# Last value projection in two halves of columns, other spacing of weight loads, a third gather buffer, and part of the key norm inside the query stage

**Trace summary.** How to read it: one execution, slowest core, us unless ns; L and a number is a source line. 1 busy time by engine, 2 the same in 40 slices (tenths; PEclk the granted TensorE clock), 3 DMA queues, 4 the chain that set the end, 5 groups by cost and what they waited for, 6 DMA issues and landing times.

```text
span 1820.7 us, 33556 instructions; the slowest of 8 cores (1784.6 to 1820.7 us)
## 1 busy us (share of the span) xinstructions
PE 1674.7 (92%) x13133; PEld 1031.5 (57%) x13135; DVE 1094.0 (60%) x2082; ACT 737.8 (41%) x1373; POOL 250.7 (14%) x447
## 2 busy tenths in 40 slices
PE   3789999999999999898999999999998777999994
PEld 1444444444656666543844555555554356999994
DVE  4858644344878865298633667667677779313324
ACT  3530000000323352288612566566567778232151
POOL 0000011011111112100200011011101001322224
PEclk9999999999999999998999999999999979999997
DMA  8996849589999975868763789999867156899954
GB/s 212 305 267 163 172 66 186 76 137 161 177 184 231 231 150 87 231 193 219 231 107 72 99 111 157 116 113 154 129 109 160 21 134 186 243 301 293 255 140 77
DMA packets 74007, 302.94 MB, mean 166 GB/s; under 512 B 11530, under 2 KB 14602, under 8 KB 68594
## 3 DMA queue, kind: packets, MB, share of 16 engines
q0 software_dynamic: 49216, 225.38, 65.6%
q1 hardware_dynamic: 24052, 74.48, 13.2%
q10 hardware_dynamic: 576, 0.86, 0.2%
HBM read 436.30 MB, written 89.13 MB: 289 GB/s over the span
## 4 chain that ended last, share of the span: by engine, by line
PE 47%; DVE 4%; ACT 4%; DMA 3%; issue 2%; POOL 0%; ACTq 0%; DVEq 0%; POOLq 0%
PE ps L2474 13%; PE ps L1943 12%; PE ps L1939 10%; PE ps L1661 3%; PE ps L1235 2%; ACT b_pb L2167 2%; DVE b_dsum L2292 2%; PE ps L2030 1%; PE ps L1845 1%; PE ps L2057 1%; DMA b_xg<-xn_rows,b_gx 1%; PE ps L2309 1%; DMA b_ring<-wb 1%; DMA out_own<-b_y,b_oi 1%; ACT b_xn L1783 1%
## 5 line engine op out<-in xcount | busy, mean ns | idle before, releaser
L866 PE MATMUL ps<-b_ring,b_xn 128*128 128x512 bf16 x1664 | 375.4, 384 | 7.1 <-DMA b_ring<-wu 6.6
L2167 ACT ACTIVATE b_pb<-ps,b_bz 128x384 bf16<-128x384 f32 x464 | 258.2, 578 | 187.2 <-PE ps L2030 143.4
L1235 PE MATMUL ps<-b_xn,b_ring 128*128 128x256 bf16 (+1 forms) x1536 | 271.5, 328 | 5.4 <-DMA b_ring<-wu 3.9
L866 PEld LDWEIGHTS ps<-b_ring,b_xn 128*128 128x128 bf16 x1664 | 162.0, 99 | 196.2 <-issue 10.0
L1939 PE MATMUL ps<-b_xn,b_ring 128*128 128x512 bf16 x1024 | 256.0, 382 | 0.7 <-DMA b_ring<-wu 0.7
L2292 DVE TENSOR_TENSOR b_dsum<-b_dsum,b_pb 128x384 f32<-128x384 f32 x368 | 204.4, 555 | 82.5 <-ACT b_pb L2167 71.5
L1943 PE MATMUL ps<-b_ring,b_xn 128*128 128x512 bf16 x1024 | 246.2, 379 | 0.0
L1235 PEld LDWEIGHTS ps<-b_xn,b_ring 128*128 128x128 bf16 x1536 | 148.2, 98 | 94.9 <-issue 8.2
L2539 DVE TENSOR_TENSOR b_x<-ps,b_x 128x384 f32<-128x384 f32 x128 | 71.3, 557 | 165.7 <-PE ps L2474 165.7
L2612 POOL DMA_DIRECT2D b_ring<-wu x161 | 86.6, 548 | 544.7 <-PE ps L1235 138.1
L1943 PEld LDWEIGHTS ps<-b_ring,b_xn 128*128 128x128 bf16 x1024 | 95.4, 98 | 85.4 <-issue 0.2
(11 more groups left out here) (212 smaller groups left out, 2164.0 us busy)
## 6 DMA issues: line engine op xcount, KB each, us to landing
b_ring<-wu POOLq DMA_DIRECT2D x161, 512.0 KB, 14.3
wb<-wu POOLq DMA_DIRECT2D x128, 512.0 KB, 11.8
b_ring<-wb POOLq DMA_DIRECT2D x128, 512.0 KB, 8.4
b_xb<-x_all SPq DMA_DIRECT2D x20, 1024.0 KB, 17.0
b_tab<-tabf SPq DMA_DIRECT2D x16, 768.0 KB, 13.0
b_tk<-tabk SPq DMA_DIRECT2D x40, 256.0 KB, 15.5
b_xp<-x_cols SPq DMA_DIRECT2D x24, 256.0 KB, 4.9
out_own<-b_xp SPq DMA_DIRECT2D x24, 256.0 KB, 6.1
```

The costliest lines, as they stand in the source:

```text
L866: i = pe.matmul(b.ps[n % 4][:], b.xn[:, ct, t * P:(t + 1) * P], w[:, (ct % 4) * 512:(ct % 4) * 512 + 512], start=(ct == 0), stop=(ct == CT ...
L1235: i = pe.matmul(ps[:, 0:cw], wt[:, ct * P:(ct + 1) * P], b.xn[:, ct, r.L * P + c0:r.L * P + c0 + cw], start=(ct == 0), stop=(ct == CT - 1))
L2167: act.activation(b.pb[ti % r.npb][:, 0:cw], b.ps[2 + ti % 2][:, 0:cw], AF.Exp, bias=b.bz[:, h % 2, k:k + 1]).then_inc(s["ex"], c.up("ex", ti))
```

**Starting point.**

| what | us |
|---|---|
| median of the timed runs (lowest, highest) | 2021.02 (1822.21, 2062.13) |
| the profiled execution | 1822.58 |
| its span, slowest core (7, odd) | 1820.7 |
| slowest even core (0) | 1818.9 |
| spans of cores 1 to 6 | 1809.9, 1789.2, 1814.4, 1786.0, 1784.6, 1797.0 |
| core 7: TensorE busy, share of the span | 92% |
| core 7: VectorE, ScalarE | 60%, 41% |

**Task.**

```python
xn = layernorm(x)                                   # x: (4, 2048, 2048)
s  = retention(xn, w_qkv, w_g) @ w_proj             # 16 heads of 128, decay mask, group norm, gate
# router: argmax of three; 0: xn + bias, 1: xn + low rank, 2: transformer layer
h  = layer_norm(xn) * ln1_scale + ln1_bias
q, k, v = h @ wq.T, h @ wk.T, h @ wv.T              # 16 heads of 128
ctx = softmax(causal(q @ k.T / sqrt(128))) @ v
y  = xn + ctx @ wo.T
y  = y + gelu(layer_norm(y) @ w_ff1.T) @ w_ff2.T
out = x + s * silu(choice of the three)
```

**Change tried.** There are four parts.

1. The values of heads 12 to 15 were one group of 512 columns, projected between the tiles of heads 8 to 11. Now columns 0 to 255 (heads 12, 13) are projected there, and columns 256 to 511 (heads 14, 15) between the tiles of heads 12 and 13, half of the row tiles in each.
2. The loads of quarter q of a later projection range, and of the first four query weights, wait for an earlier output: `q * OT // 8 - 1` in place of `(q * OT + 3) // 4 - 1`, with OT 10 or 6.
3. Odd cores gather routed rows into three buffers in place of two.
4. The last 24 (even cores) or 16 (odd cores) norm steps leave the projection stage and are done in the query stage, one after every second query eviction.

```diff
+    def values(self, g):
+        return (g, 0, 512) if g < 3 else (3, (g - 3) * 256, 256)
...
-            fv = [("FV", g, t) for t in range(split[h % 4], split[h % 4 + 1])] if g < 4 else []
+            at = split if g < 4 else [0, self.TT // 2, self.TT, self.TT, self.TT]
+            fv = [("FV", g, t) for t in range(at[h % 4], at[h % 4 + 1])]
...
-                        i = pe.matmul(ps[:], b.xn[:, ct, x[2] * P:(x[2] + 1) * P],
-                                      wt[:, (ct % 4) * 512:(ct % 4) * 512 + 512],
+                        wt = b.ring[self.slot(("FV", vg, ct // 4))]
+                        i = pe.matmul(ps[:, 0:vw], b.xn[:, ct, x[2] * P:(x[2] + 1) * P],
+                                      wt[:, (ct % 4) * 512 + v0:(ct % 4) * 512 + v0 + vw],
...
-                    n = (p - 1) * r.OT + (q * r.OT + 3) // 4 - 1
+                    n = (p - 1) * r.OT + q * r.OT // 8 - 1
                     pool.wait_ge(s["pj"], c.at("pj", n))
...
+        self.rows = 3 if left else 2
...
-        if st >= 2:
-            pool.wait_ge(s["pc"], c.at("pc", r.pidx[("TS", st - 2, 1)]))
+        if st >= r.rows:
+            pool.wait_ge(s["pc"], c.at("pc", r.pidx[("TS", st - r.rows, 1)]))
...
+    def norm_later(self):
+        return H * self.r.NR // 2
...
     def act_q(self, act):
+        todo = self.norm_steps()
+        k = len(todo) - self.norm_later()
         for n in range(H * r.NR):
...
             act.activation(b.q[:, h, c0:c0 + cw], b.ps[5 + n % 3][:, 0:cw], AF.Copy,
                            scale=float(P) ** -0.5).then_inc(s["qe"], c.up("qe", n))
+            if n >= 2 and n % 2 == 0:
+                self.act_norm(act, k, todo[k])
+                k += 1
+        self.act_norm(act, k, todo[k])
...
     def dve_q(self, dve):
...
             dve.tensor_tensor(b.q2[n % (QN + 2)][:, 0:cw], q, q, op=ALU.mult).then_inc(s["q2"], c.up("q2", n))
+            if n % 2 == 1:
+                x = later + n // 2
+                self.dve_norm(dve, x, todo[x])
```

More of the change, by code:

```diff
@@ L53 @@
 QN = 6
+XG = ["xg0", "xg1", "yo1", "yo2"]
 class Role:
@@ L202, in plan_ffn @@
         for m, x in enumerate(self.fpieces):
-            banks = (0, 1) if x[0] != "FV" and x[1] > self.late else (0, 1, 6)
+            last_heads = x[1] > self.late if x[0] != "FV" else x[1] == 4 and self.late < H
+            banks = (0, 1) if last_heads else (0, 1, 6)
             bank = next(k for k in ended if k in banks)
@@ L230, in plan_ffn @@
             big = [x for x in ph[h + 1] if x[0] in ("FK", "FV")]
-            wide = [self.all_ch[x[2]][1] if x[0] == "FK" else 512 for x in big for _ in range(4)]
+            wide = [self.all_ch[x[2]][1] if x[0] == "FK" else self.values(x[1])[2]
+                    for x in big for _ in range(4)]
             T = sum(wide)
@@ L390, in fv @@
                 add(("FV", g, q), U_FV + g * 4 + q, 9 + q if g % 2 else vs[q],
-                    ("fp", self.fidx[("FV", g, TT - 1)]))
+                    ("fp", self.fidx[("FV", g if g < 3 else 4, TT - 1)]))
         def fk(h):
@@ L467, in plan_units @@
             m = self.pidx[("R2", self.range_of[st])]
-            if st >= 2:
-                m = max(m, self.pidx[("TS", st - 2, 1)])
+            if st >= self.rows:
+                m = max(m, self.pidx[("TS", st - self.rows, 1)])
             ex.setdefault(after(m), []).append(("slot", st))
@@ L670, in __init__ @@
         self.xg = [m.new(f"xg{i}", [P, C], BF16) for i in range(2)]
+        self.xg += [m.new(f"xg{i}", [P, C], BF16) for i in range(2, r.rows)]
         m.top = z1
@@ L1278, in pe_s1 @@
                 st, hf = x[1], x[2]
-                pe.wait_ge(s["xg%d" % (st % 2)], c.at("xg%d" % (st % 2), st))
+                xg = XG[st % r.rows]
+                pe.wait_ge(s[xg], c.at(xg, ("g", st)))
                 for k in range(8):
                     i = pe.transpose(self.bf(m % 3)[:, k * P:(k + 1) * P],
-                                     b.xg[st % 2][:, (hf * 8 + k) * P:(hf * 8 + k + 1) * P], eye)
+                                     b.xg[st % r.rows][:, (hf * 8 + k) * P:(hf * 8 + k + 1) * P], eye)
             i.then_inc(s["pc"], c.up("pc", m))
@@ L1701, in act_s3 @@
             act.activation(b.so[n % 3][:], b.ps[n % 3][:], AF.Copy).then_inc(s["scp"], c.up("scp", n))
-        while k < len(todo):
+        while k < len(todo) - self.norm_later():
             self.act_norm(act, k, todo[k])
@@ L1747, in norm_shares @@
     def norm_shares(self):
-        todo, N = self.norm_steps(), 4 * self.r.OT
+        todo, N = self.norm_steps()[:-self.norm_later()], 4 * self.r.OT
         work = [x[3] + 200 for x in todo]
@@ L1873, in act_q @@
         r, b, s, c = self.r, self.b, self.s, self.c
+        todo = self.norm_steps()
+        k = len(todo) - self.norm_later()
         for n in range(H * r.NR):
-            h, k = divmod(n, r.NR)
-            _, _, c0, cw = r.ranges[k]
+            h, rg = divmod(n, r.NR)
+            _, _, c0, cw = r.ranges[rg]
             act.wait_ge(s["fq"], c.at("fq", n))
@@ L1893, in dve_q @@
             dve.memset(b.ps[2 + k][:], 0.0).then_inc(s["pz"], c.up("pz", ("q", k)))
+        todo = self.norm_steps()
+        later = len(todo) - self.norm_later()
         for n in range(H * r.NR):
@@ L1932, in pe_s4 @@
                 else:
+                    vg, v0, vw = r.values(x[1])
                     for q in range(4):
-                        w = ("FV", x[1], q)
+                        w = ("FV", vg, q)
                         pe.wait_ge(s[self.wsem(w)], c.at(self.wsem(w), w))
@@ L1941, in pe_s4 @@
                     else:
-                        wt = b.ring[self.slot(("FV", x[1], ct // 4))]
-                        i = pe.matmul(ps[:], b.xn[:, ct, x[2] * P:(x[2] + 1) * P],
-                                      wt[:, (ct % 4) * 512:(ct % 4) * 512 + 512],
+                        wt = b.ring[self.slot(("FV", vg, ct // 4))]
+                        i = pe.matmul(ps[:, 0:vw], b.xn[:, ct, x[2] * P:(x[2] + 1) * P],
+                                      wt[:, (ct % 4) * 512 + v0:(ct % 4) * 512 + v0 + vw],
                                       start=(ct == 0), stop=(ct == CT - 1))
@@ L2053, in pe_context @@
                 pe.wait_ge(s["cx"], c.at("cx", g - 2))
-            if k == 0 and h % 4 == 0:
-                pe.wait_ge(s["fve"], c.at("fve", r.fidx[("FV", h // 4, r.TT - 1)]))
+            if k == 0 and h in (0, 4, 8, 12, 14):
+                pe.wait_ge(s["fve"], c.at("fve", r.fidx[("FV", h // 4 + (h == 14), r.TT - 1)]))
         p = self.width(b.pb[ti % r.npb][:, 0:cw], k)
@@ L2238, in dve_s4 @@
                 g, t = x[1], x[2]
-                if g >= 2 and t == 0:
+                if g in (2, 3) and t == 0:
                     dve.wait_ge(s["fa"], c.at("fa", 4 * (g - 1) * r.TL - 1))
-                dve.tensor_copy(b.vg[g % 2][:, t, :], ps[:]).then_inc(s["fve"], c.up("fve", m))
+                vg, v0, vw = r.values(g)
+                dve.tensor_copy(b.vg[vg % 2][:, t, v0:v0 + vw], ps[:, 0:vw]
+                                ).then_inc(s["fve"], c.up("fve", m))
             elif x[0] == "KN":
@@ L2639, in pool_guard @@
             pool.wait_ge(s["fp"], c.at("fp", r.fidx[("FK", H - 1, len(r.all_ch) - 1)]))
-            pool.wait_ge(s["fp"], c.at("fp", r.fidx[("FV", 3, r.TT - 1)]))
+            pool.wait_ge(s["fp"], c.at("fp", r.fidx[("FV", 4, r.TT - 1)]))
         else:
@@ L2652, in pool_extra @@
         st = x[1]
-        g = "xg%d" % (st % 2)
+        g = XG[st % r.rows]
         pool.wait_ge(s["dve"], c.at("dve", ("ix", r.range_of[st])))
@@ L2658, in pool_extra @@
                 pool.wait_ge(s[row], c.at(row, r.TT - 1 - q))
-        if st >= 2:
-            pool.wait_ge(s["pc"], c.at("pc", r.pidx[("TS", st - 2, 1)]))
+        if st >= r.rows:
+            pool.wait_ge(s["pc"], c.at("pc", r.pidx[("TS", st - r.rows, 1)]))
         pool.indirect_dma_start(
-            out=b.xg[st % 2][:], out_offset=None, in_=d["xn_rows"][0:r.OWN, :],
+            out=b.xg[st % r.rows][:], out_offset=None, in_=d["xn_rows"][0:r.OWN, :],
             in_offset=bass.IndirectOffsetOnAxis(ap=b.gx[:, st:st + 1], axis=0)
-        ).then_inc(s[g], c.up(g, st, 16))
+        ).then_inc(s[g], c.up(g, ("g", st), 16))
     def pool_row(self, pool, st):
```

**After the run.** The edit cost 0.96% of the run time.

| what | before | after |
|---|---|---|
| median of the timed runs, us (lowest, highest) | 1829.50 (1818.13, 2062.13) | 1840.07 (1839.21, 1884.05) |
| the profiled execution, us | 1822.58 | 1840.04 |
| slowest even core, its span | 0: 1818.9 | 0: 1837.7 |
| slowest odd core, its span | 7: 1820.7 | 7: 1805.0 |
| spans of cores 1 to 6 | 1809.9, 1789.2, 1814.4, 1786.0, 1784.6, 1797.0 | 1794.9, 1817.4, 1792.6, 1829.8, 1786.0, 1826.0 |

The changed kernel took 1.0096 times as long as the one before, 95% interval 1.0053 to 1.0138: about 1% slower, where 1807 us were forecast.

What follows compares the result with a forecast made beforehand. Even cores, by core 0, were to end last: 1818.9 less 12 us net (9 to 10 projection, 4 heads, minus 1.5 norms) gives 1807; odd cores, less 36, 1785. Predicted 1807 us against 1822, range 1790 to 1818.

Steps and rivals of the forecast that it cites:

- Even cores, projection stage: Projection stage of core 0: loads five row tiles earlier hide 7.8 us idle and about 2 of clock, gaining 9 to 10.
- Even cores, heads: Late heads of even cores: half of the last values, put into heads 12 and 13, fills perhaps 4 us of gaps.
- Its way to a slower kernel: Norm steps ahead of query evictions hold TensorE up, 24 times 0.5 us; earlier weight loads crowd out row loads: 1832 us.
- the tail that the forecast had put at 1.5: Query stage of even cores: moved norms cost some 1.5 us, since the last one follows the last query.
- Odd cores, heads: Heads 12 and 13 of odd cores: value matmuls taken from full heads fill both heads' gaps, gaining 11 us.
- Odd cores, projection and queries: Core 7: 13 us from projection idle time and clock, about 5 after the tail from spreading ScalarE's norm steps.
- Odd cores, gathers: Gathers of core 7 leave 6.8 of 28 us idle at clock 0.88; a third buffer should save 7 us.
- Which core ends last: Even cores set the end at 1807 us; odd cores end at 1785, most of their gain not seen.

**Why the prediction was wrong.**

**The main cause of the loss: values of the last heads in halves keep four weight slots (buffers on the chip that hold loaded weights) busy until late, and GpSimd, which issues loads in one fixed order, stands behind them.** On core 0 it waited 49.00 us for the last value matmuls; the DMA share from 1225 to 1255 us fell from 0.97 to 0.02; then eleven loads of output-projection weights went out at once at 1257.42, in place of nine at 1220.83. The residual rows, which VectorE adds to the output projection's results and which were requested at 1272 us as before, had to share the DMA engines with that heap, and the slowest needed 39.5 us to land in place of 16.7. TensorE waited 22.4 us for the additions in the output projection, in place of 3.0, and the stage grew from 71.0 to 92.1 us. With the halves alone on the kernel before, the time was 1.0097 of it, as much as the whole change (1.0096); with everything but the halves it was 0.9994. With no part of the change but the same loads held back until 38 us before the stage (35 in the changed kernel), the output projection grew to 85.0 us on core 0 while the heads stayed at 381.7. That is 14 of the stage's 21 us there, and 16 of 22 on average over the even cores; what makes the other 6 or 7 stays open. Of core 0's whole loss, 30 us in its mean span, the output projection has 21 and the heads 8.

**Even cores, projection stage: right in kind, and in size by luck.** The forecast was that earlier weight loads would hide 9 to 10 us on core 0. It came to 10.2 (156.5 to 146.3), with TensorE busy for 60.00 of 60 us. But in that one execution core 0 had a worse projection stage than most: its mean span before is 1808.6 us, not 1818.9. With the old spacing of loads the stage took only 148.9 and 146.6 us on core 0 in the profiled executions of two other kernels, with the new one 146.3 or 146.4 in all four. With load spacing and third buffer alone, core 0's mean span was 1808.8. So the sum started some 10 us too high and then took those 10 us off as a gain.

**Even cores, heads: wrong in sign.** The forecast had 4 us of gaps filled by values moved into heads 12 and 13. The gaps there did close: 29.65 of 30 us busy from 1225 to 1255, in place of 24.93. But gaps opened in the heads that the values had left (8 to 11): TensorE was busy for 35.89 of 40 us from 1163 to 1203, where the comparable stretch before, 8 us later as the heads began some 7 us later, had 39.10 (length, then busy us and instructions of TensorE, its weight loads, VectorE, ScalarE and GpSimd, then granted clock, DMA share and GB/s):

```profile
1171.00:1211.00 40.00, 39.10 (x270) 22.80 (x274) 25.37 (x50) 30.09 (x60) 4.33 (x9) 1.00 1.01 118
```

There TensorE now waited for the exponentials. The stage grew from 381.7 to 389.8 us, and to 388.2 with the halves alone. The step that failed was to treat the donating heads as full of matmuls. On even cores they were full only with the values in them. Here are the waits of TensorE for the exponentials (us in total, times, the longest) from 1120 to 1290 us, before, then after.

```profile
PE ps L2030 <- ACT a_pb L2167: 8.3, 12, 1.2
```

```profile
PE ps L2056 <- ACT a_pb L2193: 14.1, 17, 1.4
```

From 1093 to 1206 us alone, the donating heads after the change, they were 8.7 us; before it there was no such wait from 1093 to 1221:

```profile
PE ps L2056 <- ACT a_pb L2193: 8.7, 10, 1.4
```

**The missing term.** The forecast has no line for when slots come free: it put the output projection's change at nothing, and the stage grew by 21 us. It priced the halves by TensorE's work alone, whose columns indeed did not change. Its way to a slower kernel was another one: norm steps in front of the query evictions (ScalarE's copies of the results out of TensorE's buffers), 24 times 0.5 us on an even core. That did not happen: the query stage of core 0 grew by 2.1 us, about the tail that the forecast had put at 1.5, and with the norm steps moved but the values whole its mean span was 1808.1.

**Odd cores, heads: right in kind, smaller in size.** 11 us were forecast from the gaps of heads 12 and 13; core 7 gained 7.5 (569.1 to 561.6), and 10.0 with the halves alone. The gaps of the late heads closed. But from 1328 to 1355 us, just ahead of them, TensorE was busy for only 23.66 of 27 us, where it had 27.00 and 26.23 in the windows from 1323 to 1377 before: here too gaps opened in the heads that gave their values away, which can account for a part of what is missing. Core 7, two windows before, then two after (columns as above):

```profile
1377.00:1404.00 27.00, 21.56 (x142) 10.97 (x141) 20.75 (x39) 19.57 (x39) 5.29 (x10) 1.00 0.96 227
1404.00:1431.00 27.00, 21.55 (x134) 11.05 (x133) 20.39 (x40) 19.12 (x39) 0.53 (x1) 0.94 0.43 68
```

```profile
1355.00:1382.00 27.00, 26.99 (x227) 20.03 (x225) 20.93 (x43) 16.75 (x32) 0.00 (x0) 1.00 0.20 70
1382.00:1409.00 27.00, 26.99 (x208) 18.07 (x207) 19.23 (x40) 18.10 (x35) 0.00 (x0) 1.00 0.01 2
```

The odd cores' DMA engines rest just the same (share 0.20 and 0.01), and their output projection stays at 49.5 us. Their kernel asks for three of four parts of the residual when head 12 begins, not after the last keys. That this is why they are spared was argued from the code and not tried.

**Odd cores, projection and queries: wrong.** 13 and 5 us were forecast, 18 together. The projection did shrink by 10.3 us on core 7, but the queries grew from 34.6 to 43.7. I had read ScalarE's first eviction at 881.0 us as 10 us of delay; the first query matmul was at 877.9, since the projection stage ended later than I took it to, and TensorE waited only 0.6 us for an eviction, so there was little delay to win. What bounds the two stages together on odd cores is, by the rows, the norm work of VectorE and ScalarE, though no run took some of it away: TensorE finished sooner and then waited, 4.9 us for the first eviction and 4.0 for the last norm step. After the change, core 7, end of the projection, middle and end of the queries:

```profile
858.00:870.00 12.00, 7.10 (x85) 6.59 (x83) 10.84 (x22) 10.28 (x20) 3.13 (x6) 0.86 0.86 277
870.00:890.00 20.00, 20.00 (x330) 20.00 (x328) 11.95 (x28) 14.32 (x28) 3.17 (x6) 1.00 0.65 223
890.00:902.00 12.00, 8.23 (x135) 8.03 (x132) 6.69 (x16) 7.78 (x16) 3.17 (x6) 0.93 0.60 97
```

VectorE and ScalarE have 10.84 and 10.28 of the first 12 us busy while TensorE has 7.10; in the last 12 us TensorE runs dry again. Without the moved norm steps and the halves, projection and queries of the odd cores took 132.0 us on average, 132.4 before the change and 134.5 after it. Moving the steps was thus a cost of some 2.5 us there, where a gain of 5 had been forecast.

**Odd cores, gathers.** 7 us were forecast for the third buffer. The projection stage of core 7 began 9.1 us earlier after the change, but only 3.5 earlier with load spacing and third buffer alone. Averaged over the odd cores it began at 775.6 to 777.8 us in the three kernels with two buffers and at 769.4 to 773.4 in the four with three: some 5 us. TensorE's wait for gathered rows on core 7 fell from 6.8 to 2.4 us. Right in kind, then, and near in size.

**Which core ends last: right by luck.** The forecast was that an even core would end last and hide most of the odd cores' gain. So it came, but because core 0 went from 1808.6 to 1838.4 us in the mean, and not because the odd cores gained the 36 us forecast: core 7 gained 10.5 (1818.5 to 1808.0). Without the halves, core 7 ended last.

**What to carry to other kernels.**

When matmuls are moved later, the buffers they read are held longer; follow each buffer to the next load that goes into it, and then to every load queued behind that one on the same engine. A DMA share that falls to nothing in the middle of a kernel, with a burst behind it, can be a debt that the next stage pays: here the even cores paid it through the residual rows, 384 or 512 KB a load on another queue, while the odd cores had the same rest and paid nothing. And a stage that got shorter has gained only if the stage after it did not grow: add up both, on every kind of core, and take a core's time from several executions before a sum starts from it.

**What the runs showed of the hardware that was not expected.**

Narrow value matmuls showed no cost on TensorE by themselves: in the changed kernel eight of 128x256 between two score tiles showed 1.04 us, as four of 128x512 keys did (1.03 us). Each of them has a weight load of its own, 98 to 100 ns on average, for half the columns, and yet TensorE was at clock 1.00 and busy for 29.65 of 30 us from 1225 to 1255. VectorE did pay: two copies of 128x256 took 420 ns each, one of 128x512 had taken 683.

The clock fell where TensorE waited for the residual. After 10 us with 7.91 of work at clock 1.00, it was 0.58 in the 10 us from 1303 in which TensorE ran no matmul, near the lower of its two levels (0.50, 1.2 GHz), and 0.70 over the next 20 us, in which it worked for 12.75. The first of those losses costs nothing, the second adds to the wait.
